# A recommendation tower on one core: the last tile's gram moved ahead of owed layers, and the first pair of tiles looking up six tables instead of eight

### What is the reference?

```python
e = jnp.stack([tbl_0[ids[:, 0]], ..., tbl_25[ids[:, 25]]], axis=1)          # (2048, 26, 128)
combined = jnp.concatenate([dense[:, None, :], e], axis=1)                  # (2048, 27, 128)
inter = jnp.einsum('bfd,bgd->bfg', combined, combined)[:, TRIU_I, TRIU_J]   # (2048, 351)
h = jnp.concatenate([dense, inter, dense], axis=1)                          # (2048, 607)
h = jnp.maximum(h @ W_top1 + b_top1, 0.0)                                   # 512
h = jnp.maximum(h @ W_top2 + b_top2, 0.0)                                   # 256
y = h @ W_top3                                                              # (2048, 1)
```

### What was edited?

`NFIRST` goes from 8 to 6: for the first pair of tiles six tables are looked up, and two are gathered instead, one row per tile and table (four gathers more in all). The slots are renumbered so that these two stand right behind the 18 gathered ones, and the last group of tiles 0 and 1 has four rows instead of two; there are five groups per tile as before. The dense parts of the first layer keep their number and follow the look-ups. In the last tile all five groups are now turned, and its gram is taken, ahead of layer 2 of the last pair and of the layers of tile 14; the other engines' lists follow. The functions `turn`, `look`, `gram`, `layer1` and `layer3` are the same.

```diff
@@ -31,19 +31,16 @@
 FETCHED = [f for f in range(NE) if f not in LOOKED]
 NFETCH = len(FETCHED)
 
-SLOT_FEATURE = [0] + [f + 1 for f in FETCHED] + [f + 1 for f in LOOKED]
-
-NFIRST = 8
+NFIRST = 6
+
+SLOT_FEATURE = [0] + [f + 1 for f in FETCHED] + [f + 1 for f in LOOKED[NFIRST:] + LOOKED[:NFIRST]]
+HOT_SLOT = [SLOT_FEATURE.index(f + 1) for f in LOOKED]
 
 
 def groups_of(t):
 
-    slots = list(range(1, 1 + NFETCH))
-    groups = [slots[a:a + PER_GROUP] for a in range(0, NFETCH, PER_GROUP)]
-    if t < 2:
-        extra = list(range(1 + NFETCH + NFIRST, NF))
-        groups += [extra[a:a + PER_GROUP] for a in range(0, len(extra), PER_GROUP)]
-    return groups
+    slots = list(range(1, 1 + NFETCH + (NHOT - NFIRST if t < 2 else 0)))
+    return [slots[a:a + PER_GROUP] for a in range(0, len(slots), PER_GROUP)]
 
 
 
@@ -365,6 +362,9 @@
             def layer2(b):
                 n = width(b)
                 wait(pe, s_y, b)
+                if b == len(BATCHES) - 3:
+
+                    pe.wait_ge(s_pe, TILES - 1)
                 for m in range(M2):
                     for c in range(K2):
                         if m == 0 and c % 2 == 0:
@@ -397,6 +397,7 @@
                         last = pe.matmul(last_ph1[m], w1_sb[:, c, bass.ts(m, P)], pairs_t[:, c, 0:P], start=False,
                                          stop=(c == KP - 1))
                     last.then_inc(s_l1, 1)
+                layer3(b - 1)
                 for s in s_pick:
                     pe.wait_ge(s, TILES)
                 for m in range(M2):
@@ -420,7 +421,8 @@
                 dense_part(g)
             for table in range(FIRST[1], NFIRST):
                 look(0, table)
-                dense_part(table)
+            for i in range(FIRST[1], len(DENSE_PARTS)):
+                dense_part(i)
             pe.wait_ge(s_pads, 3)
             for t in range(1, TILES - 1):
                 k = (t + 1) // 2
@@ -465,23 +467,22 @@
             turn(t, 0)
             gram(t - 1, 0)
             gram(t - 1, 1)
+            turn(t, 1)
             layer1(pair, 0)
-            turn(t, 1)
+            turn(t, 2)
+            turn_pairs(t - 1, pair)
+            turn(t, 3)
+            turn(t, 4)
             layer1(pair, 1)
-            turn(t, 2)
+            gram(t, 0)
+            gram(t, 1)
             layer2(pair)
-            turn(t, 3)
-            layer3(pair)
-            turn_pairs(t - 1, one)
             layer1(one, 0)
             layer1(one, 1)
+            layer3(pair)
+            turn_pairs(t, two)
             layer2(one)
-            turn(t, 4)
-            gram(t, 0)
-            gram(t, 1)
             last_layer1_dense()
-            layer3(one)
-            turn_pairs(t, two)
             last_layers()
 
         def pick(eng, copy, t, rects, engine):
@@ -593,11 +594,11 @@
                 made = make_hot_until(made, made + 1)
             t = TILES - 1
             pair, one, two = len(BATCHES) - 3, len(BATCHES) - 2, len(BATCHES) - 1
+            flip(t)
+            pick(dve, copy, t, RECTS[0::2], 0)
             relu2(pair)
             put_y(pair)
             relu2(one)
-            flip(t)
-            pick(dve, copy, t, RECTS[0::2], 0)
             put_y(one)
             dve.wait_ge(s_l3, two)
             for m in range(M2):
@@ -647,7 +648,7 @@
                     free_x(2 * k + 1)
                 t = 2 * k % XT
                 rows = xt[:, t:t + 2, 0:P * NF].rearrange("p t (g q f) -> p t q g f", q=Q, f=NF)
-                copy(rows[:, :, :, :, 1 + NFETCH + table],
+                copy(rows[:, :, :, :, HOT_SLOT[table]],
                      p_hot[:, at % 2, 0:WIDE].rearrange("p (t q g) -> p t q g", t=2, q=Q)).then_inc(s_x_hot, 1)
 
             def copy_pairs(t):
@@ -689,10 +690,10 @@
                         copy_hot(0, n - 2)
                     if n - 2 < FIRST[1]:
                         copy_fetch(0, n - 2)
-                    copy_dense_part(n - 2)
-            for table in range(NHOT - 2, NFIRST):
-                copy_hot(0, table)
-                copy_dense_part(table)
+                    if n - 2 < FIRST[1]:
+                        copy_dense_part(n - 2)
+            for i in range(FIRST[1], len(DENSE_PARTS)):
+                copy_dense_part(i)
             copy_dense(1)
             for t in range(1, TILES - 1):
                 k = (t + 1) // 2
@@ -730,17 +731,17 @@
             t = TILES - 1
             pair, one, two = len(BATCHES) - 3, len(BATCHES) - 2, len(BATCHES) - 1
             copy_fetch(t, 0)
+            copy_fetch(t, 1)
             pick(act, copy, t - 1, RECTS[1::2], 1)
             relu1(pair, 0)
-            copy_fetch(t, 1)
-            relu1(pair, 1)
             copy_fetch(t, 2)
             copy_fetch(t, 3)
+            copy_fetch(t, 4)
+            relu1(pair, 1)
             copy_pairs(t - 1)
+            pick(act, copy, t, RECTS[1::2], 1)
             relu1(one, 0)
             relu1(one, 1)
-            copy_fetch(t, 4)
-            pick(act, copy, t, RECTS[1::2], 1)
             copy_pairs(t)
             act.wait_ge(s_l2, two)
             for m in range(M1):
```

### What did one profiled run look like?

One profiled execution on the slowest core, in us unless ns is written; L12 is line 12 of the kernel. 1 busy time (PEld: TensorE's weight loads), 2 busy tenths in 40 slices (PEclk: granted clock), 3 DMA queues, 4 the chain that ended last, 5 costly groups with the idle time before them and its releaser, 6 DMA issues.

```text
span 400.2 us, 14529 instructions
## 1 busy us (share of the span) xinstructions
PE 363.5 (91%) x6420; PEld 305.6 (76%) x6420; DVE 168.8 (42%) x663; ACT 140.1 (35%) x301; POOL 282.4 (71%) x295
## 2 busy tenths in 40 slices
PE   0599999998999989998989999999999999979877
PEld 0377788887878778786868888787888888768665
DVE  3699945444435434435325434433345421201102
ACT  4478433433324233224314243223224232233112
POOL 6788777777777777777777777777777777777100
PEclk9989999999999999999999999999999999999899
DMA  7857313121321113111222113121111111111000
GB/s 267 315 188 219 107 57 108 55 56 54 104 58 51 55 55 105 54 56 54 89 73 57 56 52 108 54 56 55 54 55 55 55 54 55 57 54 57 13 3 2
DMA packets 13680, 31.32 MB, mean 78 GB/s; under 512 B 5545, under 2 KB 6194, under 8 KB 13490
## 3 DMA queue, kind: packets, MB, share of 16 engines
q0 software_dynamic: 9216, 18.89, 16.3%
q1 hardware_dynamic: 4402, 11.50, 8.2%
HBM read 30.36 MB, written 0.01 MB: 76 GB/s over the span
## 4 chain that ended last, share of the span: by engine, by line
POOL 44%; PE 30%; issue 16%; DMA 5%; DVE 2%; ACT 1%; SPq 0%; DVEq 0%
POOL emb L271 44%; PE p_hot L303 13%; PE ph L361 5%; PE pgram L317 3%; DMA emb<-tbl 3%; PE p_fetch L291 3%; DMA emb<-tbl,ids_sb 2%; PE pmix L372 2%; PE pmix L344 1%; PE ph L344 1%; DVE late L505 1%; ACT parts L611 1%; PE pmix L380 0%; PE pgram L406 0%; PE p_hot L361 0%
## 5 line engine op out<-in xcount | busy, mean ns | idle before, releaser
L271 POOL DMA_INDIRECT emb<-tbl,ids_sb x288 | 281.5, 978 | 88.7 <-issue 85.9
L303 PE MATMUL p_hot<-onehot,parts 128*128 128x256 bf16 x1536 | 181.9, 276 | 16.4 <-DVE onehot L520 14.9
L303 PEld LDWEIGHTS p_hot<-onehot,parts 128*128 128x128 bf16 x1536 | 150.0, 99 | 43.2 <-issue 18.9
L520 DVE TENSOR_SCALAR onehot<-ids,row_of 128x256 bf16<-128x256 int16 x512 | 107.9, 299 | 124.3 <-PE p_hot L303 124.2
L611 ACT ACTIVATE xt<-p_hot 128x256 f32<-128x256 f32 x64 | 41.6, 650 | 131.4 <-PE p_hot L303 131.0
L611 ACT ACTIVATE xt<-p_fetch 128x512 f32<-128x512 f32 (+1 forms) x80 | 52.9, 661 | 52.6 <-PE p_fetch L291 52.5
L317 PE MATMUL pgram<-xt 128*32 128x26 f32 x4096 | 54.9, 194 | 6.9 <-issue 3.1
L317 PEld LDWEIGHTS pgram<-xt 128*32 128x32 f32 x4096 | 45.3, 109 | 19.4 <-issue 15.7
L291 PE MATMUL p_fetch<-ident,emb 128*128 128x128 f32 x288 | 46.0, 278 | 8.0 <-DMA emb<-tbl,ids_sb 7.9
L361 PE MATMUL ph<-late,w_sb 128*128 128x256 f32 (+1 forms) x180 | 43.5, 387 | 1.2 <-ACT h L674 0.6
L291 PEld LDWEIGHTS p_fetch<-ident,emb 128*128 128x128 f32 x288 | 33.2, 141 | 13.9 <-DMA emb<-tbl,ids_sb 11.9
(11 more groups left out here) (56 smaller groups left out, 113.9 us busy)
## 6 DMA issues: line engine op xcount, KB each, us to landing
emb<-tbl,ids_sb POOLq DMA_INDIRECT x288
emb<-tbl SPq DMA_DIRECT2D x8, 512.0 KB, 4.2
ids<-ids_hot SPq DMA_DIRECT2D x8, 512.0 KB
dense_sb<-dense_t SPq DMA_DIRECT2D x1, 1024.0 KB, 10.0
w_sb<-w1p SPq DMA_DIRECT2D x1, 768.0 KB
w_sb<-w SPq DMA_DIRECT2D x1, 512.0 KB
w_sb<-w1a SPq DMA_DIRECT2D x1, 256.0 KB, 6.4
h<-w1b SPq DMA_DIRECT2D x1, 256.0 KB, 7.3
```

Of the source, the lines that this page charges most:

```text
L271: pool.indirect_dma_start(out=emb[:, i % PLACES, n, :], out_offset=None, in_=tables[f], in_offset=bass.IndirectOffsetOnAxis(ap=ids_sb[:, t ...
L303: last = pe.matmul(p_hot[:, at % 2, 0:WIDE], parts[:, table, part, v, :], onehot[:, at % RING, v, :], start=(part == 0 and v == 0), stop=( ...
L520: last = dve.tensor_scalar(onehot[:, at % RING, v, :], ids_16[:, k % 2, table, :], row_of[:, v:v + 1], None, ALU.is_equal)
```

### How long did it take before?

| | before |
|---|---|
| time, median of 3 (us) | 401.71 (400.57 to 403.8) |
| profiled execution: time / span (us) | 401.99 / 400.2 |
| PE (TensorE matmul) busy | 363.5 us, 91% |
| POOL (GpSimd) busy | 282.4 us, 71% |
| DVE (VectorE) busy | 168.8 us, 42% |
| ACT (ScalarE) busy | 140.1 us, 35% |
| mean granted TensorE clock | 0.991 |

### Faster or slower?

New time over old: 1.0136, so slower.

| | before | after |
|---|---|---|
| time, median of 10 runs each (us) | 401.90 | 408.41 |
| range of the runs (us) | 399.91 to 404.10 | 404.64 to 410.77 |
| profiled execution: time / span (us) | 401.99 / 400.2 | 407.95 / 406.1 |
| ratio of the times (95% interval) | | 1.0136 (1.0092 to 1.0181) |
| gathers issued, the last one at (us) | 288, 370.73 | 292, 376.20 |

A forecast was written before the change was run, and what follows sets the result against it. GpSimd's gathers were taken to set the pace: last landing at 378.2 us, then 24.4 us of TensorE work and 4.6 us to the end, span 407.2, times 1.5 us above spans; predicted 408.3 us, 8 in 10 between 405.2 and 410.6.

The forecast's parts named there:

- four more shift everything behind them by 5.0 us: Gathers of the first pair on GpSimd: four more at 1.25 us delay everything that hangs on gathers, never absorbed later.
- TensorE idle for 3.8 and 1.9 us ahead of the fourth and fifth group: Last tile: both groups are turned before the last pair's second half of layer 1, so TensorE waits for their gathers.
- The tail from the last landing to the end: TensorE's work after 378.2 us: a list of 24.4 us, then 4.6 us from the last layer 2 to the end.
- The gram of the last tile: Item of TensorE's list after the last landing: 4.5 us, from 385.21 to 389.69 us in the kernel before.
- Layer 1 of the single tile: Item of TensorE's list after the last landing, behind layer 2: 4.0 us.
- the half of layer 1 behind the waits: Second half of layer 1 of the last pair, on TensorE after the last group's turn: 3.7 us.
- this fall: TensorE's clock falling after its idle time in the new tail: could cost 1.5 us.
- The last landing: Last gather on GpSimd: goes out at 375.7 instead of 370.7 us and lands at 378.2 us.
- the allowance between time and span: Whole kernel: times lie 1.5 us above spans.
- the two corrections that it named and didn't add: In the tail: overlapping starts, worth perhaps 1 us, and a clock fall after the idle, which could cost 1.5 us.
- The way to no loss: Early slow gathers shrink by the four new ones' cost; last landing stays at 373.2, time about 403 us; within 1%: 0.11.

### Why was the prediction right, and where its terms were off?

**The main cause: four more gathers on the engine that sets the pace.** The kernel gathers rows on GpSimd, one DMA per 128 rows, each 0.94 us and 0.30 us of issue, from 3 us to the last tile without a stop. The change adds four, and the kernel went from 401.9 to 408.4 us. The prediction said that four more shift everything behind them by 5.0 us. The last gather went from 370.73 to 376.20 us, 5.5 us; a single pair of traces says little on the exact size, as in the traces with 288 gathers the last one went out anywhere from 367.72 to 372.52 us. With the four gathers alone, and the old order of the last tile, the kernel took 405.4 us against 401.1 (+4.3 us, ratio 1.0121). With four gathers of middle tiles left out of the changed kernel it took 403.9, and its ratio to the kernel before fell from 1.0136 to 1.0038 (both by undisturbed runs). Fewer look-ups on TensorE gave nothing back, since TensorE only waited longer: with the four gathers alone its waits for gathered rows grew from 7.9 to 15.3 us.

**The second part: the new order of the last tile puts the last gathers on the path.** The prediction had this in its sum: TensorE idle for 3.8 and 1.9 us ahead of the fourth and fifth group (the trace has 3.97 and 1.46); its span of 407.2 us is 2.0 us above the old span of 400.2 and the 5.0 of the gathers. The new order alone, with the old number of gathers, took 404.4 us against 401.1 (+3.3, ratio 1.0126). That its waits for the last gathers turn it into a loss was shown by leaving the six gathers of these groups out: then the old order took 400.1 us and the new one 396.6. Out of their way the new order is worth 3.4 us, of which the hidden flip and picks of the last tile are the likely reason; but it takes all five groups before the owed layers, and the waits and what follows them cost more. Beside the four gathers its share is smaller and not settled: the changed kernel has a ratio of 1.0136, and with the old order but the same gathers it was 1.0121, so the predicted 2.0 us is neither shown nor refuted. Later, in the experiments, I supposed that the order was worth nothing beside the gathers; this fell.

**Terms that were mis-sized, and cancelled.** The tail from the last landing to the end was put at 29.0 us and measured 27.3. The gram of the last tile was put at 4.5 us, from the kernel before, where a pause of 1.99 us split it; here it ran in 2.3 us, and the pause, 0.37 us, came in layer 2. Layer 1 of the single tile was put at 4.0 and took 3.6. Against that, the half of layer 1 behind the waits took 4.68 us instead of 3.7, its first six matmuls at the clock of 1.2 GHz; the prediction had named this fall, at perhaps 1.5 us, and left it out of the sum. The last landing was put at 378.2 and came at 378.79, as the gathers took about 0.5 us more in all than those before plus four (285.8 us busy against 281.5). The sum gave a span of 407.2 against 406.1, and the allowance between time and span was 1.5 us where this execution had 1.85. With that allowance the sum makes 408.7, not the 408.3 us that the prediction wrote; the 0.4 us between them has no term, only the two corrections that it named and didn't add (1 us off, 1.5 us on). So 408.3 us against a median of 408.41 owes its last microsecond to errors that cancel; single executions lay between 404.6 and 410.8.

**The way to no loss** was that the stretched gathers at the start would shrink as VectorE makes fewer one-hot tables. They didn't: the changed kernel has five gathers above 2 us, the one before four. Their number goes by the execution more than by the kernel: one, three and five in the three traces of six tables with 292 gathers, one and four in those of eight tables with 288. By the coincidences in the traces it is the splitting of the tables in three parts that stretches them, and the change leaves that alone: VectorE's 16 subtractions for it stand in both pages.

**What stays open.** How much of the +3.3 us of the order is the wait and how much the clock and the pause behind it. With half of layer 1 moved into the longer wait, this wait fell to 0.43 us, yet the time stayed at 407.2 us: in its trace the gram paused for 1.31 us, and the granted clock was 0.52 over 10 us. And the parts don't add: 3.3 us for the order and 4.3 for the gathers make 7.6, where the whole change cost 6.5; by the ratios it is 2.5% against 1.36%. The traces offer a reason: with the order alone a pause of 2.10 us lay in the last gram and layer 2 behind it took 5.41 us, and from the fifth group to the end it was 31.3 us; in the changed kernel the pause lay in layer 2 and was 0.37 us, and the same stretch took 27.3 us. The times bear it out without isolating it: with the new order and 288 gathers, the kernel with six tables has a ratio of 1.0038 and the one with eight 1.0126.

### What carries over to other kernels?

Where the chain shows one engine issuing without a stop, price a trade by what it adds to that engine, however much it takes from the busiest one: here TensorE is 91% busy and lost two look-ups, GpSimd at 71% was the pace, and four of its instructions cost 4 to 5 us. And a reorder near the end should be checked against the times at which the last inputs land: the old order, which kept owed layers in front of the last groups, was 3.3 us faster while the gathers were there, and 3.4 us slower once they were gone. Filling one wait isn't a gain by itself: half of layer 1 moved in front of the last two groups left the kernel at 407.2 us. Time several executions before a gain of 1% from idle time is believed: those of the kernel before lay between 396.7 and 403.4 us on one chip.

### What did the runs show of the hardware?

**A gather beside a two-input VectorE instruction.** With the same 288 gathers, the last one went out at 370.73 us before and at 367.72 us with only the order changed; the gathers of the first 45 us make most of the 3 us, as some take more than twice the usual 0.94 us. From the changed kernel, the gathers and VectorE's list (start us, us, what):

```profile
21.34 2.16 POOL L268 DMA_INDIRECT emb<-tbl,ids_sb  x1 [0.30 <-issue]
...
21.47 1.22 DVE L511 TENSOR_TENSOR parts<-late,parts 128x1024 bf16<-128x1024 f32 x1
```

and from the kernel with only the new order:

```profile
21.20 1.15 POOL L271 DMA_INDIRECT emb<-tbl,ids_sb  x1 [0.30 <-issue]
...
21.46 1.21 DVE L513 TENSOR_TENSOR parts<-late,parts 128x1024 bf16<-128x1024 f32 x1
```

A gather that starts 0.13 us ahead of the subtraction takes 2.16 us, about one subtraction more than 0.94; this one, 0.26 us ahead, takes 1.15. (At 0.26 us it goes either way: the changed kernel's gather of 25.06 us, as far ahead, takes 2.29.) In the traces of 288 gathers one to five are stretched above 2 us, and the last gather goes out between 367.72 and 372.52 us. That VectorE's subtraction is what stretches them rests on these coincidences, not on a run without it. The Trainium skill, page "SBUF — State Buffer", section "Who interferes with whom", has it that an instruction of VectorE with two inputs in SBUF contends with one of GpSimd that reads SBUF, and that the order of issue decides who is blocked. The traces agree with the first, by the 2.16 us beside a subtraction of 1.22. They don't bear out the second: all these gathers started ahead of the subtraction, and with the same 0.26 us one took 1.15 us and another 2.29.

**A pause of TensorE at a fixed place of its list.** Each kernel has a pause of 0.4 to 2.3 us in or near the last gram that no semaphore ends. It isn't spread by chance. Before, the last gram stops after 149 matmuls; with six tables and the old order after 194:

```profile
388.50 1.86 PE L314 MATMUL pgram<-xt 128*32 128x26 f32 x194 [0.55 <-ACT xt L609]
392.30 0.73 PE L314 MATMUL pgram<-xt 128*32 128x26 f32 x62 [1.93 <-issue]
```

The list is 44 matmuls shorter (6376 against 6420), and the pause comes 45 matmuls later in the gram; the gram of tile 14 agrees, with 145 and 190. In the new order with eight tables the place is after 219; 44 more is 263, beyond the gram's 256, and both kernels with six tables and this order run the gram in one piece and stop 8 matmuls into layer 2, for 0.37 and 0.56 us. Counted over the whole list, the pause in tile 14's gram comes after matmul 5877 or 5878 in every kernel, and the last one after 6254 to 6257 in all but one, whatever they do there. The exception is the changed kernel with half of layer 1 moved ahead of the last two groups: its pause lies after 136 matmuls of the last gram, which is 6129, 128 fewer than the 6257 of the changed kernel. From the pause in tile 14's gram to the last one it is 377 to 379 matmuls, and 251 in the exception: three and two steps of about 126. So the place looks tied to the count in the list, in even steps of which not every one shows, as a supply of instructions in blocks would do; that cause is an inference, and why the exception pauses one step sooner is open. In the last gram such a place cost 1.3 to 2.3 us, among the long matmuls of layer 2 0.4 to 0.6.

**The clock after short waits.** In the changed kernel the granted clock fell to 0.50 (1.2 GHz) within the wait of 3.97 us and stayed there through the one of 1.46. In both kernels with the new order and eight tables another fall followed the pause of 2.1 to 2.3 us in the gram, and sixteen matmuls of layer 2 took 5.41 us instead of 3.47. Idle time of that length doesn't always bring a fall: before, with the pause of 1.99 us in the same gram, the granted clock was 1.00 from 386 to 390 us. The Trainium skill, page "TensorE: Matmul & The Clock Gate", section "What's actually happening", says that the clock is throttled by default and that activity releases it; the traces agree in that each of these falls came behind idle time, and the clock came back while TensorE worked.
